# Two conditional layers on one core: table load, input rows, the place of layer 0, and five paced products

## The chip, the cores and the metric

The kernel runs on one core of a Trainium2 chip. The metric is the device time of one execution in microseconds (us), the median of several. Engines: TensorE (PE; its weight loads are listed as PEld), VectorE (DVE), ScalarE (ACT), GpSimd (POOL) and SyncE (SP), which issues all DMAs here.

## The reference

`x` is 8 items of 256 tokens by 256 features. Layer 0 is a linear layer with eight low-rank updates mixed by the item's condition; layer 1 is a gated MLP, a shared one plus the two routed experts that the condition chooses.

```python
# layer 0, added to x
out = einsum('btc,oc->bto', x, W_base) + b_base
lora = einsum('bter,eor,be->bto', einsum('btc,erc->bter', x, As), Bs, w)
x = x + out + lora * 2.0
# layer 1, added to x: for the shared MLP and, weighted, for the top two of eight experts
gelu(x @ gate) * (x @ up) @ down            # 256 -> 1024 -> 256
```

## The kernel before

Every fp32 product is made of three TensorE products of rounded parts: a value is split into `hi` (ACT copies it to fp32r, a rounded form) and `lo` (DVE subtracts `hi` from the value), and `product` (L627) adds lo\*hi, hi\*lo and hi\*hi. One such product is a weight load of 128 x 128 and a matmul of 256 columns.

Items go in four pairs (`PAIRS`). A pair has 24 steps (`STEPS`): 8 chunks of the shared MLP and 16 quarters of routed experts, in the order `KINDS` (shared, quarter, quarter, ...) or, for the first pair, `FIRST_KINDS` (shared 0 and 1, then quarters 0 and 1, shared 2, quarters 2 and 3, shared 3, ...). In step s TensorE makes the gate and up products (`gate_up`, 24 matmuls), then the down products of step s-2 (`down`, 12 matmuls). ACT makes `gelu` of the gate, the `hi` part of the weights needed two steps later (`w_hi`, from `w_raw`) and `hid_hi`; DVE makes `hid` = gelu \* up, the `lo` part of those weights (`w_lo`) and `hid_lo`. Each engine works through its list in order; semaphores hold it where an operand is not there.

Within a pair the next pair's layer 0 is made as well. Steps (L57): at `X_STEP` 3 and 4 ACT and DVE make the parts of the mixed low-rank factor (`mixed_b`) and of the next x (`x_hi`, `x_lo`), one item a step; at `LORA_STEP` 6 TensorE makes the low-rank weight (`lora`, 12 matmuls); at `W_STEP` 8 and 9 DVE adds the base weight (`w0_make`) and ACT and DVE split it (`w0_hi`, `w0_lo`); at `L0_STEP` 11 TensorE makes layer 0 (`layer0`, 24 matmuls); at `X1_STEP` 13 and 14 `x1` and its parts are made.

The start, before pair 0: TensorE runs products of zeros in bf16 (`keep_busy`), `first_lora`, seven more of them, `first_layer0` (six passes of four matmuls; ahead of the last, three more of zeros), then `keep_steady(STEADY)`: five fp32r products of parts that are there already, into `out_ps`, whose result nobody reads. Then `first_two_steps` (L752) goes in passes: shared chunk 0 with `x1_hi` of item 0, then with `x1_lo` of item 0, and so on. ACT loads the table of exponentials, makes `a_hi`, `mixed_b_hi`, the routing's exponentials (L404), `x_hi` of item 0 (L405), the Gelu table (L406), `w0_hi`, `x_hi` of item 1, and on. POOL makes the first `x_lo`s. DVE's first `w0_make` waits for `base`.

SP's list in `load_pair` (L235): the quarters' loads in order, each waiting until its buffer of four is free; the first pair's shared chunks after every second quarter (`load_shared`, which from chunk 2 on waits for an `s_lo` of DVE); the next x (`load_x`) ahead of quarter 4 (`RAW` is 4), so in the first pair behind the load of shared chunk 3.

Of the kernel before, what the change touches and what calls it, by code (L numbers as in the profile page):

```python
# [6 lines left out]
def cond_resid_kernel(nc, x, small, base_wT, experts, shared, outT, B, E):  # L7
# [16 lines left out]
    ALU, ACT, AX = mybir.AluOpType, mybir.ActivationFunctionType, mybir.AxisListType  # L24

    P = 128
    H, T = x.shape[0] // B, x.shape[1]
    KH = H // P
    ITEMS = 2
    PT = ITEMS * T  # L30
# [21 lines left out]
    RAW = 4  # L52
    SPLIT = 4
    AHEAD = 2
    TOP = 8
    WARM, WARM_LORA, WARM_X_LO, STEADY = 15, 7, 3, 5
    X_STEP, LORA_STEP, W_STEP, L0_STEP, X1_STEP = 3, 6, 8, 11, 13  # L57

    def kinds_of(it):

# [24 lines left out]
    with ctx:  # L85
# [84 lines left out]
        y_stored = [sem(f"y_stored{m}") for m in range(KH)]  # L170
        last_y_done, last_y_stored = sem("last_y_done"), sem("last_y_stored")

        x_v = x.rearrange("(b k p) t -> p (b k) t", p=P, k=KH)
        outT_v = outT.rearrange("(k p) t -> p k t", p=P)

        def out_of(it, i, m):
# [28 lines left out]
        def cols(start, n):  # L205
            return slice(start, start + n) if isinstance(start, int) else bass.ds(start, n)
# [4 lines left out]
        @block.sync  # L211
        def _(sp):
            numbers = top_e[:].rearrange("p b n -> p (b n)")

            def load_x(it):
                sp.wait_ge(x1_done, it * ITEMS)
                sp.dma_start(x_in[:].rearrange("p (n t) -> p n t", t=T),
                             x_v[:, cols(it * (ITEMS * KH), ITEMS * KH), :]).then_inc(x_loaded, 16)

            def load_first_x(i):  # L220
                sp.dma_start(x_in[:, i * IC:(i + 1) * IC].rearrange("p (k t) -> p k t", t=T),
                             x_v[:, i * KH:(i + 1) * KH, :]).then_inc(first_x_loaded[i], 16)

            def load_shared(j):
                if j >= 2:
                    sp.wait_ge(s_lo_done, 1 if j == 2 else j)
                sp.dma_start(s_raw_of(j), shared[j * P:(j + 1) * P, :]) \
                  .then_inc(second_s_loaded if j == 1 else s_loaded, 16)

            def store_y(it):  # L230
                for m in range(KH):
                    sp.wait_ge(y_done, it * KH + (m + 1))
                    sp.dma_start(outT_v[:, m, cols(it * PT, PT)], y[:, m, :]).then_inc(y_stored[m], 16)

            def load_pair(it, first=False, last=False):  # L235
                for r in range(ROUTED):
                    if r == RAW + AHEAD and not first:

                        store_y(it - 1)
                    if r == RAW and not last:  # L240
                        load_x(it + 1)
                    item, choice = r // (2 * QUARTERS), r // QUARTERS % 2
                    if r % QUARTERS == 0:
                        if first and r == 0:
                            sp.wait_ge(chosen, 1)
                        elif first and item > 0:
                            sp.wait_ge(chosen, B)
                        e = sp.value_load(numbers[0:1, cols(it * (ITEMS * TOP) + item * TOP + choice, 1)],
                                          min_val=0, max_val=E - 1)
                        row = sp.snap(e * (QUARTERS * P))  # L250
                    if not first or r >= RAW:

                        sp.wait_ge(w_lo_done, it * ROUTED + (r - RAW + 1))
                    elif r == RAW - 1:
                        sp.wait_ge(s_lo_done, 2)
                    if first and r == 0:
                        sp.dma_start(w_raw[:, 0, 0:CW], experts[bass.ds(row, P), 0:CW]) \
                          .then_inc(first_half_w_loaded, 16)
                        sp.dma_start(w_raw[:, 0, CW:QW], experts[bass.ds(row, P), CW:QW]).then_inc(w_loaded[0], 16)
                    else:  # L260
                        sp.dma_start(w_raw[:, r % RAW, :], experts[bass.ds(row + (r % QUARTERS) * P, P), :]) \
                          .then_inc(w_loaded[r % RAW], 16)
                    if first and r % PER_S == PER_S - 1 and 2 + r // PER_S < CHUNKS:
                        load_shared(2 + r // PER_S)

            sp.dma_start(small_in[:, 0:BIAS_AT], small[:, 0:BIAS_AT]).then_inc(a_loaded, 16)
            sp.dma_start(small_in[:, BIAS_AT:], small[:, BIAS_AT:]).then_inc(small_loaded, 16)
            load_first_x(0)
            sp.dma_start(base[:].rearrange("p (k n) -> p k n", k=KH), base_wT.rearrange("(k p) n -> p k n", p=P)) \
              .then_inc(base_loaded, 16)  # L270
            load_first_x(1)
            load_shared(0)
            load_shared(1)
            load_pair(0, first=True)
            with sp.Fori(1, PAIRS - 1) as it:
                load_pair(it)
            load_pair(PAIRS - 1, last=True)
            last = (PAIRS - 1) * PT
            sp.wait_ge(last_y_done, KH)
            sp.dma_start(outT_v[:, :, last:last + T], y[:, :, 0:T]).then_inc(last_y_stored, 16)  # L280
            for m in range(KH):
                sp.wait_ge(last_y_done, KH + m + 1)
                sp.dma_start(outT_v[:, m, last + T:last + PT], y[:, m, T:PT]).then_inc(last_y_stored, 16)
            for m in range(KH):
                sp.wait_ge(y_stored[m], 16 * (PAIRS - 1))
            sp.wait_ge(last_y_stored, 16 * (1 + KH))
# [16 lines left out]
        def _(act):  # L303
# [55 lines left out]
            def pair(it, first=False, last=False):  # L359
                for s, (is_shared, n) in enumerate(kinds_of(it)):  # L360
                    act.wait_ge(gate_ready, it * STEPS + (s + 1))
                    if not first or s >= 2:
                        act.wait_ge(hid_done, it * STEPS + (s - 1))
                    nc.scalar.activation(gelu[:, s % 2, :], gate_ps[s % 2][:], ACT.Gelu_apprx_tanh) \  # L364
                      .then_inc(gelu_done, 1)
                    if first and s < AHEAD:
                        if s == 0:
                            quarter_part(it, 1, known_free=True)
                    elif first and s + AHEAD < STEPS:
                        next_shared, next_n = FIRST_KINDS[s + AHEAD]  # L370
                        if next_shared:
                            shared_part(next_n)
                        else:
                            quarter_part(it, next_n, known_free=True)
                    elif is_shared:
                        pass
                    elif n + AHEAD < ROUTED:
                        quarter_part(it, n + AHEAD)
                    elif not last:
                        quarter_part(it + 1, n + AHEAD - ROUTED)  # L380
                    act.wait_ge(hid_done, it * STEPS + (s + 1))
                    if not first or s >= HB:
                        act.wait_ge(down_done, it * STEPS + (s - HB + 1))
                    nc.scalar.activation(hid_hi[:, s % HB, :], hid[:, s % 2, :], ACT.Copy).then_inc(hid_hi_done, 1)  # L384
                    if not last:
                        for i in range(ITEMS):
                            if s == X_STEP + i:
                                mixed_b_part(it + 1, i)
                                x_part(it + 1, i)
                            if s == W_STEP + i:  # L390
                                w0_part(it + 1, i)
                            if s == X1_STEP + i:
                                x1_part(it + 1, i)
# [8 lines left out]
                mixed_b_part(0, i)  # L402
            act.wait_ge(routing, 2)
            nc.scalar.activation(shifted[:], shifted[:], ACT.Exp).then_inc(shifted_exp, 1)  # L404
            x_part(0, 0)  # L405
            nc.scalar.activation(table[:, 2:3], table[:, 3:4], ACT.Gelu_apprx_tanh)  # L406
            for i in range(ITEMS):
                w0_part(0, i)
            x_part(0, 1)
# [12 lines left out]
        def _(dve):  # L422
# [122 lines left out]
            def pair(it, first=False, last=False):  # L545
                for s, (is_shared, n) in enumerate(kinds_of(it)):
# [33 lines left out]
                    if not last:  # L580
                        for i in range(ITEMS):
                            if s == X_STEP + i:
                                mixed_b_part(it + 1, i)
                                x_part(it + 1, i)
                            if s == W_STEP + i:
                                w0_make(it + 1, i)
                                w0_part(it + 1, i)
                            if s == X1_STEP + i:
# [37 lines left out]
        def _(pe):  # L626
# [240 lines left out]
                for _ in range(n):  # L867
                    nc.tensor.matmul(out_ps[0][:, 0:T], idle[:, 0:P], idle[:], start=True, stop=True)

            def keep_steady(n):  # L870
                for _ in range(n):
                    nc.tensor.matmul(out_ps[0][:, 0:T], w0_hi[:, 0, 8:8 + P], x_hi[:, 0:T], start=True, stop=True)

            pe.wait_ge(idle_set, 1)
            keep_busy(WARM)
            pe.wait_ge(a_hi_done, 1)
            first_lora()
            keep_busy(WARM_LORA)
            first_layer0()
            keep_steady(STEADY)  # L880
            pair(0, first=True)
            for it in range(1, PAIRS - 1):
                pair(it)
# [48 lines left out]
```

## Time and profile before

| what | us |
|---|---|
| three runs | 421.66, 422.0, 437.12 (median 422.0) |
| the profiled execution | 422.17 |
| its span, first to last instruction | 420.4 |
| TensorE busy in the span | 414.9 |
| VectorE busy | 281.3 |
| ScalarE busy | 229.7 |

The profiled execution's time is 1.77 us more than its span; that lies around the span. The rows are of this one execution. Times in rows count from the span's start. A row of the timeline is one instruction or a merged run of equal ones ("x4"); its first number is the start, its second the duration. TensorE's matmuls overlap: a matmul of 0.28 us starts about 0.115 us after the one before, so distance from start to start is the cost of one, not the duration.

### The profile page before, as it was taken

The page shows a single profiled execution, that of the slowest core. Times are in us where ns is not written, and L with a number is a line of the kernel's source. Part 1 is how long each engine was busy: PE and PEld are TensorE (multiplying, and loading weights), DVE is VectorE, ACT ScalarE, POOL GpSimd, SP SyncE. Part 2 cuts the span into 40 slices and gives each one's busy share as a digit, 9 for nine tenths or more (in the row PEclk, how much of TensorE's full clock was granted, in tenths as well). Part 3 has the DMA queues.
Part 4 walks back from the last instruction along what each step waited for, and adds up shares of the span by engine and source line. Part 5 has one row for each costly group of instructions (what it writes and reads, how often), then busy time and mean ns, then how long its engine had stood idle before and what let it go on. Part 6 is the DMA issues. An engine that isn't in the chain of part 4 may idle for free.

```text
span 420.4 us, 9056 instructions
## 1 busy us (share of the span) xinstructions
PE 414.9 (99%) x3630; PEld 412.8 (98%) x3630; DVE 281.3 (67%) x365; ACT 229.7 (55%) x305; POOL 3.6 (1%) x8
## 2 busy tenths in 40 slices
PE   7999999999999999999999999999999999999997
PEld 6999999999999999999999999999999999999997
DVE  5889685877587576576567847577556666655653
ACT  7746654756557445464545745356545545554441
POOL 3000000000000000000000000000000000000000
PEclk9999999999999999999999999999999999999999
DMA  7744334446544244224544323424424643242001
GB/s 248 268 163 177 140 137 189 175 164 220 201 152 169 114 151 149 72 81 151 201 151 164 117 93 130 151 76 141 147 96 143 202 151 113 113 145 82 2 0 51
DMA packets 14662, 58.79 MB, mean 140 GB/s; under 512 B 1440, under 2 KB 4512, under 8 KB 14624
## 3 DMA queue, kind: packets, MB, share of 16 engines
q1 hardware_dynamic: 14624, 58.24, 39.7%
q8 instruction: 29, 0.48, 0.5%
q14 instruction: 9, 0.07, 0.1%
HBM read 56.14 MB, written 2.10 MB: 139 GB/s over the span
## 4 chain that ended last, share of the span: by engine, by line
PE 97%; DMA 1%; SPq 0%; DVE 0%; issue 0%; ACT 0%
PE gate_ps L630 10%; PE up_ps L632 10%; PE gate_ps L632 10%; PE up_ps L630 10%; PE up_ps L631 10%; PE gate_ps L631 10%; PE out_ps L632 9%; PE out_ps L630 9%; PE out_ps L631 9%; PE l_ps L630 2%; PE l_ps L632 2%; PE l_ps L631 2%; DMA base<-base_wT 1%; PE up_ps L814 1%; PE gate_ps L814 1%; PE l_ps L684 1%
## 5 line engine op out<-in xcount | busy, mean ns | idle before, releaser
L464 DVE TENSOR_TENSOR w_lo<-w_raw,w_hi 128x1536 fp32r<-128x1536 f32 (+1 forms) x65 | 112.4, 1729 | 9.1 <-ACT w_hi L357 9.1
L364 ACT ACTIVATE gelu<-gate_ps 128x512 f32<-128x512 f32 x96 | 57.0, 594 | 88.6 <-PE gate_ps L632 87.0
L357 ACT ACTIVATE w_hi<-w_raw 128x1536 fp32r<-128x1536 f32 x63 | 93.5, 1484 | 3.8 <-PE out_ps L632 3.8
L384 ACT ACTIVATE hid_hi<-hid 128x512 fp32r<-128x512 f32 x96 | 60.5, 631 | 61.4 <-DVE hid L555 37.6
L558 DVE SCALAR_TENSOR_TENSOR hid<-gelu,route_w,up_ps 128x512 f32<-128x512 f32 x64 | 47.7, 745 | 64.6 <-PE up_ps L632 41.8
L464 DVE TENSOR_TENSOR hid_lo<-hid,hid_hi 128x512 fp32r<-128x512 f32 x96 | 66.0, 687 | 18.7 <-ACT hid_hi L384 18.7
L630 PE MATMUL gate_ps<-x_hi,w_lo 128*128 128x256 f32 x248 | 68.6, 277 | 0.4 <-issue 0.4
L631 PE MATMUL up_ps<-x_lo,w_hi 128*128 128x256 f32 x248 | 68.6, 276 | 0.0
L631 PE MATMUL gate_ps<-x_lo,w_hi 128*128 128x256 f32 x248 | 68.6, 276 | 0.0
L632 PE MATMUL gate_ps<-x_hi,w_hi 128*128 128x256 f32 x248 | 68.5, 276 | 0.0
L632 PE MATMUL up_ps<-x_hi,w_hi 128*128 128x256 f32 x248 | 68.5, 276 | 0.0
L630 PE MATMUL up_ps<-x_hi,w_lo 128*128 128x256 f32 x248 | 68.5, 276 | 0.0
L630 PE MATMUL out_ps<-hid_hi,w_lo 128*128 128x256 f32 x224 | 62.0, 277 | 0.0
L631 PE MATMUL out_ps<-hid_lo,w_hi 128*128 128x256 f32 x224 | 61.9, 276 | 0.0
L632 PE MATMUL out_ps<-hid_hi,w_hi 128*128 128x256 f32 x224 | 61.9, 276 | 0.0
L630 PEld LDWEIGHTS gate_ps<-x_hi,w_lo 128*128 128x128 f32 x248 | 46.6, 188 | 0.6 <-issue 0.6
L630 PEld LDWEIGHTS up_ps<-x_hi,w_lo 128*128 128x128 f32 x248 | 46.6, 188 | 0.0
L632 PEld LDWEIGHTS gate_ps<-x_hi,w_hi 128*128 128x128 f32 x248 | 46.6, 188 | 0.0
L631 PEld LDWEIGHTS up_ps<-x_lo,w_hi 128*128 128x128 f32 x248 | 46.6, 188 | 0.0
L632 PEld LDWEIGHTS up_ps<-x_hi,w_hi 128*128 128x128 f32 x248 | 46.6, 188 | 0.0
L631 PEld LDWEIGHTS gate_ps<-x_lo,w_hi 128*128 128x128 f32 x248 | 46.6, 188 | 0.0
L630 PEld LDWEIGHTS out_ps<-hid_hi,w_lo 128*128 128x128 f32 x224 | 42.1, 188 | 0.0
(145 smaller groups left out, 851.0 us busy)
## 6 DMA issues: line engine op xcount, KB each, us to landing
w_raw<-experts SPq DMA_DIRECT2D x63, 768.0 KB, 4.4
s_raw<-shared SPq DMA_DIRECT2D x7, 384.0 KB, 3.0
outT<-y SPq DMA_DIRECT2D x7, 256.0 KB, 2.8
x_in<-x SPq DMA_DIRECT2D x3, 512.0 KB, 5.0
w_raw<-experts SPq DMA_DIRECT2D x2, 384.0 KB, 3.4
x_in<-x SPq DMA_DIRECT2D x2, 256.0 KB, 4.1
w_raw<-shared SPq DMA_DIRECT2D x1, 384.0 KB, 5.6
base<-base_wT SPq DMA_DIRECT2D x1, 256.0 KB, 4.6
```

Of the source, the lines that this page charges most:

```text
L357: nc.scalar.activation(w_hi[:, r % SPLIT, :], w_raw[:, r % RAW, :], ACT.Copy).then_inc(w_hi_done, 1)
L364: nc.scalar.activation(gelu[:, s % 2, :], gate_ps[s % 2][:], ACT.Gelu_apprx_tanh) \
L384: nc.scalar.activation(hid_hi[:, s % HB, :], hid[:, s % 2, :], ACT.Copy).then_inc(hid_hi_done, 1)
L464: return nc.vector.tensor_tensor(out, value, hi.bitcast(F32), ALU.subtract)
L558: ins = nc.vector.scalar_tensor_tensor(hid[:, s % 2, :], gelu[:, s % 2, :], w, up_ps[s % 2][:], ALU.mult, ALU.mult)
L630: nc.tensor.matmul(out, wl, xh, start=start, stop=False, skip_group_check=items_share_bank)
L631: nc.tensor.matmul(out, wh, xl, start=False, stop=False, skip_group_check=items_share_bank)
L632: return nc.tensor.matmul(out, wh, xh, start=False, stop=stop, skip_group_check=items_share_bank)
L684: ins = nc.tensor.matmul(l0_ps[i][:, m * T:(m + 1) * T], w0_part[:, i, w], x_part[:, c], start=n == 0 and m == 0 and k == 0, stop=n == len ...
L814: ins = nc.tensor.matmul(ps[s % 2][:, out], weights[:, w], x(k)[x_part], start=number == 0 and g == 0 and k == 0, stop=number == len(passe ...
```

## The change

The Gelu table is loaded right behind the routing's exponentials, ahead of `x_hi` of item 0. The host lays out `x` and `base_wT` so that a partition's row of one item (or of the base weight) is one run of 2 KB in place of two of 1 KB; the loads are written accordingly. In the first pair SP asks for the next x ahead of quarter 3 in place of quarter 4. `LORA_STEP` goes from 6 to 5, `W_STEP` from 8 (and 9) to 5 for both items, `L0_STEP` from 11 to 7, `X1_STEP` from 13 to 9. `keep_steady` and its five products are gone.

```diff
-    WARM, WARM_LORA, WARM_X_LO, STEADY = 15, 7, 3, 5
-    X_STEP, LORA_STEP, W_STEP, L0_STEP, X1_STEP = 3, 6, 8, 11, 13
+    WARM, WARM_LORA, WARM_X_LO = 15, 7, 3
+    X_STEP, LORA_STEP, W_STEP, L0_STEP, X1_STEP = 3, 5, 5, 7, 9
...
-        x_v = x.rearrange("(b k p) t -> p (b k) t", p=P, k=KH)
+        x_v = x.rearrange("(b p) n -> p b n", p=P)
...
             def load_x(it):
                 sp.wait_ge(x1_done, it * ITEMS)
-                sp.dma_start(x_in[:].rearrange("p (n t) -> p n t", t=T),
-                             x_v[:, cols(it * (ITEMS * KH), ITEMS * KH), :]).then_inc(x_loaded, 16)
+                sp.dma_start(x_in[:].rearrange("p (i n) -> p i n", n=IC),
+                             x_v[:, cols(it * ITEMS, ITEMS), :]).then_inc(x_loaded, 16)
             def load_first_x(i):
-                sp.dma_start(x_in[:, i * IC:(i + 1) * IC].rearrange("p (k t) -> p k t", t=T),
-                             x_v[:, i * KH:(i + 1) * KH, :]).then_inc(first_x_loaded[i], 16)
+                sp.dma_start(x_in[:, i * IC:(i + 1) * IC], x_v[:, i, :]).then_inc(first_x_loaded[i], 16)
...
-                    if r == RAW and not last:
+                    if r == (RAW - 1 if first else RAW) and not last:
                         load_x(it + 1)
...
-            sp.dma_start(base[:].rearrange("p (k n) -> p k n", k=KH), base_wT.rearrange("(k p) n -> p k n", p=P)) \
-              .then_inc(base_loaded, 16)
+            sp.dma_start(base[:], base_wT).then_inc(base_loaded, 16)
...
-                            if s == W_STEP + i:
+                            if s == W_STEP:
                                 w0_part(it + 1, i)
...
             nc.scalar.activation(shifted[:], shifted[:], ACT.Exp).then_inc(shifted_exp, 1)
+            nc.scalar.activation(table[:, 2:3], table[:, 3:4], ACT.Gelu_apprx_tanh)
             x_part(0, 0)
-            nc.scalar.activation(table[:, 2:3], table[:, 3:4], ACT.Gelu_apprx_tanh)
...
-                            if s == W_STEP + i:
+                            if s == W_STEP:
                                 w0_make(it + 1, i)
                                 w0_part(it + 1, i)
...
-            def keep_steady(n):
-                for _ in range(n):
-                    nc.tensor.matmul(out_ps[0][:, 0:T], w0_hi[:, 0, 8:8 + P], x_hi[:, 0:T], start=True, stop=True)
...
             first_layer0()
-            keep_steady(STEADY)
             pair(0, first=True)
...
-        "x": a["x"].transpose(0, 2, 1).reshape(B * H, T),
+        "x": a["x"].transpose(0, 2, 1).reshape(B, K, P, T).transpose(0, 2, 1, 3).reshape(B * P, K * T),
...
-        "base_wT": a["L0_cond_W_base"].T,
+        "base_wT": a["L0_cond_W_base"].T.reshape(K, P, H).transpose(1, 0, 2).reshape(P, K * H),
```

## Rows read from the trace of the kernel before

**Rows 1.** The page: busy time by engine (share of the span), xinstructions.
```profile
PE 414.9 (99%) x3630; PEld 412.8 (98%) x3630; DVE 281.3 (67%) x365; ACT 229.7 (55%) x305; POOL 3.6 (1%) x8
```

**Rows 2.** Windows: stretch, length, busy us (xinstructions) PE PEld DVE ACT POOL, clock, DMA.
```profile
20.00:34.00 14.00, 14.00 (x121) 14.00 (x120) 11.72 (x32) 8.51 (x14) 0.00 (x0) 1.00 0.48 182
35.05:420.40 385.35, 382.42 (x3372) 382.24 (x3372) 254.07 (x298) 205.66 (x267) 0.00 (x0) 1.00 0.38 132
```

**Rows 3.** Timeline of PE behind the start: start, duration, operation [idle before it].
```profile
34.38 0.28 PE L632 MATMUL out_ps<-hid_hi,w_hi 128*128 128x256 f32 x1
35.07 0.36 PE L630 MATMUL gate_ps<-x_hi,w_lo 128*128 128x256 f32 x1 [0.41 <-issue]
...
37.89 0.28 PE L630 MATMUL out_ps<-hid_hi,s_lo 128*128 128x256 f32 x1
...
135.81 0.28 PE L630 MATMUL out_ps<-hid_hi,s_lo 128*128 128x256 f32 x1
```

**Rows 4.** Timelines of SP, ACT and DVE between 14 and 36 us.
```profile
14.04 1.45 SPq L261 DMA_DIRECT2D w_raw<-experts  x2
...
25.82 0.34 SPq L227 DMA_DIRECT2D s_raw<-shared  x1
26.20 0.43 SPq L217 DMA_DIRECT2D x_in<-x  x1
...
30.68 0.63 ACT L318 ACTIVATE x_hi<-x_in 128x512 fp32r<-128x512 f32 x1 [2.32 <-DMA x_in<-x]
...
31.35 0.69 DVE L464 TENSOR_TENSOR x_lo<-x_in,x_hi 128x512 fp32r<-128x512 f32 x1 [1.10 <-ACT x_hi L318]
...
33.21 1.76 DVE L464 TENSOR_TENSOR w_lo<-w_raw,w_hi 128x1536 fp32r<-128x1536 f32 x1 [0.57 <-ACT w_hi L357]
...
35.49 0.48 DVE L474 SCALAR_TENSOR_TENSOR mixed_b_lo<-small_in,mix,mixed_b_hi 128x256 fp32r<-128x256 f32 x1
```

**Rows 5.** Timeline of all engines at the start.
```profile
5.03 0.28 PE L655 MATMUL l_ps<-mixed_b_hi,a_hi 128*128 128x256 f32 x1
...
5.17 0.63 ACT L318 ACTIVATE x_hi<-x_in 128x512 fp32r<-128x512 f32 x1 [0.53 <-DMA x_in<-x]
...
5.82 1.28 ACT L406 ACT_TABLE_LOAD   x1
...
5.95 1.27 POOL L298 TENSOR_TENSOR x_lo<-x_in,x_hi 128x512 fp32r<-128x512 f32 x1 [1.80 <-ACT x_hi L318]
5.97 0.28 PE L661 MATMUL l_ps<-mixed_b_lo,a_hi 128*128 128x256 f32 x1
...
6.68 1.29 DVE L481 TENSOR_TENSOR w<-l_ps,base 128x512 f32<-128x512 f32 x2 [0.43 <-DMA base<-base_wT]
7.12 0.20 ACT L406 ACTIVATE table<-table 128x1 f32<-128x1 f32 x1
...
7.41 1.23 ACT L325 ACTIVATE w_hi<-w 128x512 fp32r<-128x512 f32 x2
...
8.09 0.74 PE L684 MATMUL l_ps<-x_hi,w_hi 128*128 128x256 f32 x4 [1.06 <-ACT w_hi L325]
...
8.66 0.62 PE L684 MATMUL l_ps<-x_lo,w_hi 128*128 128x256 f32 x4
...
10.03 0.62 PE L684 MATMUL l_ps<-x_hi,w_lo 128*128 128x256 f32 x4
...
11.13 0.69 DVE L464 TENSOR_TENSOR x_lo<-x,x_hi 128x512 fp32r<-128x512 f32 x1
...
11.30 0.75 PE L872 MATMUL out_ps<-x_hi,w_hi 128*128 128x256 f32 x5
...
11.88 0.40 PE L747 MATMUL gate_ps<-x_hi,s_hi 128*128 128x256 f32 x2
```

**Rows 6.** Timeline of DVE in steps 4 and 5 of the second pair.
```profile
134.92 0.48 DVE L474 SCALAR_TENSOR_TENSOR mixed_b_lo<-small_in,mix,mixed_b_hi 128x256 fp32r<-128x256 f32 x1
...
138.40 0.69 DVE L464 TENSOR_TENSOR hid_lo<-hid,hid_hi 128x512 fp32r<-128x512 f32 x1
```

More of the change, by code:

```diff
@@ L26, in cond_resid_kernel @@
     P = 128
-    H, T = x.shape[0] // B, x.shape[1]
+    H = outT.shape[0]
+    T = outT.shape[1] // B
     KH = H // P
```

## The prediction

> **What bounds the kernel now.** Read the busy times first: TensorE is busy for 99% of the span, VectorE for 67%, ScalarE for 55% [rows 1]. So a cover of VectorE's or ScalarE's work wins nothing as such; time moves only by what TensorE does or waits for. Next read how far apart its matmuls start. From the first gate product at 11.88 to the last matmul of step 5 at 34.38 the program has 192 matmuls, and (34.38 - 11.88)/191 is 117.8 ns each [rows 3, 5]. From the down products at 37.89 to those at 135.81 it has 864 (36 a step, 12 of `lora`, 24 of `layer0`), and 97.92/864 is 113.3 ns [rows 3]. The same tiles, the same shapes, and the granted clock is 1.00, its upper level of 2.4 GHz, in both stretches [rows 2]. So there are two spacings, 4.4 ns apart. The change from one to the other falls on one place: at 34.38 TensorE runs dry for step 6 and starts again at 35.07; from there the short spacing holds to the end, over some 3,370 matmuls [rows 2, 3].
>
> That is the lever of this case. 3,370 times 4.4 ns is 14.9 us, and the three runs lie at 421.66, 422.0 and 437.12: the third is 15.1 above the second, just what it costs to keep the long spacing. I read it so: a run's time hangs on which spacing TensorE falls into when it last starts again. What the rows show of restarts: behind the waits of `first_lora` the matmuls from 5.03 to 5.97 are 8 intervals in 0.94 us, long (117.5) [rows 5]; behind an idle time of 1.06 us layer 0 goes 12 matmuls from 8.66 to 10.03, short (114) [rows 5]; behind the three bf16 products ahead of layer 0's last pass, with no idle time, it is long up to 34.38; behind 0.41 us it is short [rows 3], but for, as I take it, one run of the three. Nothing of this is proved by one trace; it has the right size.
>
> **The change part by part**, against the profiled execution: span 420.4, time 422.17, so 1.77 lie around the span; the median shown is 422.0.
>
> *No paced products.* The five begin at 11.30 and the first gate product at 11.88: 0.58 us go [rows 5]. What they hid: `x1_lo` of item 0 is made from 11.13 to 11.82 [rows 5]. Without them the first pass of four matmuls (4 x 0.118) ends where `x1_lo` is still being written: from 11.30 to 11.77, while the next weight load, sent one matmul early at 11.65, must wait for 11.82 and the signal behind it. I charge 0.22 (bounds: 0.05, were only 11.77 to 11.82 lost; 0.4, with the restart that the 0.69 from 34.38 to 35.07 holds over its idle 0.41). Everything of DVE and ACT in this chain hangs on the same layer 0, so a shift of the start leaves this wait as it is. Net -0.36.
>
> *Gelu table and 2 KB rows.* Layer 0 starts at 8.09 when `w_hi` (7.41) is there, and that had two releasers at once: ACT's table work ends at 7.12 + 0.20 = 7.32, and the first of DVE's two adds, started at 6.68, ends at about 7.33 [rows 5]. ACT idled 0.53 ahead of 5.17; with the table there it runs from 4.64 to about 6.14, `x_hi` from 6.2 to 6.8, and ACT is free half a microsecond sooner. DVE's add waited 0.43 for `base` [rows 5], so that is the most that 2 KB rows can bring; how much sooner `base` lands no row shows (nothing at worst). A second cap: `x_lo` on POOL needs 1.27 and now starts about 6.9 in place of 5.95, ends 8.2, and the pass at 8.66 needs it, so at most 0.3 is won [rows 5]. I take 0.2, between 0 and 0.3.
>
> The Trainium skill ("ScalarE: Activation LUTs", section "What ACT_TABLE_LOAD costs") speaks against the move: it puts a drain of 1.38 us to each switch beside a load of 1.28. By it `x_hi` would end near 8.0, `x_lo` 1.4 later, and the second pass would come 0.8 late, a loss of about that size. The trace has the load at 1.28 and the next ACTIVATE 0.02 behind it [rows 5], so no drain follows the load here.
>
> *The next x ahead of quarter 3.* Before, SP asked for it at 26.20, since it stood behind a shared chunk that had to wait until 25.82; ACT then stood 2.32 us for it at 30.68, DVE idled 1.10 and 0.57 behind ACT, and `w_lo` of quarter 3 ended at 33.21 + 1.76 = 34.97: that is what TensorE waited for at 35.07 [rows 3, 4]. Now x goes out between the two issues from 14.04 to 15.49 [rows 4], some 13 us ahead of its use, and delays quarter 3's load by one issue and 512 KB where that too is needed only near 29. DVE's `w_lo` comes 1.67 sooner, at 33.3, and `lora`, moved ahead of step 6, puts 12 matmuls (1.4 us) in front of the need. The wait is gone: 0.69 - 0.12 = -0.57.
>
> *Layer 0 earlier.* No instruction is added; 12 + 24 matmuls a pair change place. `lora` at step 5 needs `mixed_b_lo` of item 1. In later pairs it is there at 135.40, and `lora` would start at 135.81 + 12 x 0.113 = 137.17: margin 1.8 [rows 3, 6]. In the first pair it ended at 35.97 and comes 1.67 sooner, 34.30, against item 1 of `lora` at 34.5 + 0.7 = 35.2 with the long spacing, 34.35 with the short one: just in time [rows 3, 4]. Both items' `w0` now stand behind `hid_lo` of step 5 (138.40 + 0.69): two adds of 0.65, two copies of 0.62, two subtractions of 0.69, with hand-overs about 4.0, so done near 143.1; `layer0` behind step 7 starts four blocks behind `lora` (24 + 12 + 24 + 12 matmuls, 8.2 us, from 138.5), at 146.7 [rows 3, 5, 6]. Queued behind these waits are ACT's `gelu` and DVE's `hid` of step 6, some 2 us late; step 6 of later pairs is a shared chunk with no weights to split, and TensorE next asks for that `hid` in step 8. Cost nothing; were the cover gone, a late `hid` would cost those 2 us in each of three pairs.
>
> *The spacing.* With the wait at 34.38 gone, the last restart is the one at the missing `x1_lo`, near 11.6, and no later one is in sight. Whatever TensorE falls into there it keeps. Short: the 192 matmuls up to 34.38 also gain 4.4 ns, -0.85. Long: 3,370 more lose 4.4 ns, +14.9.
>
> Sum for the short one: 420.4 - 0.36 - 0.2 - 0.57 - 0.85 = 418.4, with 1.77 around it 420.2.
>
> The skill ("TensorE: Matmul & The Clock Gate", section "Back-to-back issue gap") gives a single warm gap, columns/2.4 + 2.5, 109.2 ns for 256 columns. No stretch here has it, and two others stand side by side at one clock; by a single gap the last term would be naught and the time 421.0.
>
> **The rivals.**
> *The long spacing to the end* (the other side). Place: the restart near 11.6. It decides if matmuls are still 118 apart beyond 13 us. Price: 420.4 - 0.36 - 0.2 - 0.57 + 14.9 = 434.2, time 436.0, 3.3% over 422.0. For it: the idle time there is short, a fifth of a microsecond, like the waits of `first_lora` behind which the spacing stayed long, and it comes right behind the bf16 products that bring the long one; and the change takes away the wait that rescued the run before. Against it: in both rows with a stop of 0.41 or more it came out short, and three executions of four of before ended short.
> *The moved steps stop TensorE.* Place: `lora` of the first pair, a margin of 0.05 with the short spacing. A stop of 0.3 to 0.6 there; time 420.5 to 421, and a new draw of the spacing.
> *The early x isn't early,* or DVE's list is late for another reason: the wait of 0.57 stays and draws again; 420.4 - 0.36 - 0.2 = 419.8, time 421.6.
>
> **How the numbers follow.** Forecast (short from 11.6): 0.60. Long to the end: 0.28. Stop at `lora`, short: 0.06; x late: 0.04. A gain over 2% would need a spacing below 113 for most of the run, which no row has: 0.02. About 2% is what a measurement of this kernel can tell from no change. So faster 0.02, same 0.70, slower 0.28. The likeliest case's own range: 419.4 (no wait for `x1_lo`, the cap of 0.3 reached, 0.4 unforeseen) to 422. As slower holds over 2 in 10, the range goes from 419.2 to 437.0.
>
> **What would show it.** Right: no idle row of PE at step 6; the next x landing before 22 us; `x_hi` of item 0 starting near 6.2 behind the table; an idle row of a fifth of a microsecond at 11.6; 36 matmuls of a step in 4.08 us already at 20 us. Wrong: 4.24 us a step at 200 us (the long spacing), or idle rows at `lora` or `layer0` in any pair. If the spacing changes at a place where TensorE never stopped, my reading of the third run falls.

## The result and the profile after

The changed kernel takes 420.2 us (median of 14 runs, 420.11 to 436.17), the kernel before, in the same comparison, 423.5 (14 runs, 421.66 to 439.39). The ratio of the two is 0.9944, with a 95% interval of 0.9921 to 0.9968; it leaves out runs more than 1.5% above a kernel's fastest, and since those runs are this case's subject, their times are told below. The profiled execution has a span of 418.3 us and a time of 420.19.

The windows of the changed kernel: stretch, length, busy us (xinstructions) of PE, PEld, DVE, ACT, POOL, granted clock, DMA share, GB/s.
```profile
20.00:34.00 14.00, 14.00 (x126) 14.00 (x125) 13.39 (x36) 9.60 (x15) 0.00 (x0) 1.00 0.51 181
...
200.00:214.00 14.00, 14.00 (x126) 14.00 (x125) 9.18 (x10) 7.08 (x9) 0.00 (x0) 1.00 0.51 187
```
In 14 us TensorE now touches 126 matmuls from 20 to 34 us too, where it touched 121 before [rows 2]. A window counts those that reach over its edges, so it is a means of comparison: 126 stands for the 113.3 ns between starts, 121 for the 117.8.

The timeline of DVE and PE at the last restart:
```profile
10.85 0.69 DVE L463 TENSOR_TENSOR x_lo<-x,x_hi 128x512 fp32r<-128x512 f32 x1
...
11.04 0.41 PE L746 MATMUL gate_ps<-x_hi,s_hi 128*128 128x256 f32 x2
11.29 0.39 PE L746 MATMUL up_ps<-x_hi,s_hi 128*128 128x256 f32 x2
11.60 0.50 PE L746 MATMUL gate_ps<-x_lo,s_hi 128*128 128x256 f32 x2
11.94 0.40 PE L746 MATMUL up_ps<-x_lo,s_hi 128*128 128x256 f32 x2
```
Four matmuls reach from 11.29 to 11.94, 0.65 us where four spacings of 113.3 ns are 0.45: the stop for `x1_lo`, which ends at 11.54, cost 0.20. The view lists no idle time for it, since the durations of the matmuls cover it. The timelines of SP, ACT, DVE and PE where before had its wait for the next x:
```profile
14.13 1.68 SPq L218 DMA_DIRECT2D x_in<-x  x1
...
27.51 0.62 ACT L317 ACTIVATE x_hi<-x_in 128x512 fp32r<-128x512 f32 x1
...
30.60 1.75 DVE L463 TENSOR_TENSOR w_lo<-w_raw,w_hi 128x1536 fp32r<-128x1536 f32 x1
...
32.87 0.48 DVE L473 SCALAR_TENSOR_TENSOR mixed_b_lo<-small_in,mix,mixed_b_hi 128x256 fp32r<-128x256 f32 x1
...
33.03 0.28 PE L629 MATMUL l_ps<-mixed_b_hi,a_lo 128*128 128x256 f32 x1
...
34.28 0.28 PE L631 MATMUL l_ps<-mixed_b_hi,a_hi 128*128 128x256 f32 x1
34.39 0.28 PE L629 MATMUL gate_ps<-x_hi,w_lo 128*128 128x256 f32 x1
```
The x goes out at 14.13 in place of 26.20, `x_hi` starts with no idle time, `w_lo` of quarter 3 ends at 32.35 where before it ended at 34.97, and step 6 starts at 34.39 one spacing behind `lora`: no stop [rows 3, 4].

### The profile page after: what moved, and what is told of

Same layout as the page of the kernel before. It is cut to its first block, busy times and chain, and to the rows that moved or that the text cites. A ratio compares the mean times of both kernels' runs of the same rounds, so it can differ in the third digit from the quotient of the medians.

```text
span 418.3 us, 9046 instructions
## 1 busy us (share of the span) xinstructions
PE 413.8 (99%) x3625; PEld 411.7 (98%) x3625; DVE 281.7 (67%) x365; ACT 230.1 (55%) x305; POOL 4.0 (1%) x8
## 4 chain that ended last, share of the span: by engine, by line
PE 98%; DVE 1%; DMA 1%; ACT 0%; issue 0%; SPq 0%
PE up_ps L629 10%; PE gate_ps L629 10%; PE up_ps L630 10%; PE gate_ps L630 10%; PE gate_ps L631 10%; PE up_ps L631 10%; PE out_ps L629 9%; PE out_ps L631 9%; PE out_ps L630 9%; PE l_ps L630 2%; PE l_ps L631 2%; PE l_ps L629 2%; PE up_ps L813 1%; PE gate_ps L813 1%; PE l_ps L683 1%; PE gate_ps L746 1%
## 5 line engine op out<-in xcount | busy, mean ns | idle before, releaser
L630 PEld LDWEIGHTS out_ps<-hid_lo,w_hi 128*128 128x128 f32 x224 | 42.1, 188 | 0.0
```

Source lines behind the costliest of these rows:

```text
L630: nc.tensor.matmul(out, wh, xl, start=False, stop=False, skip_group_check=items_share_bank)
```

## The experiments

Theory A is the prediction's: there are two spacings, TensorE takes one when it last starts again and keeps it. Against it stood: a stop costs only what it lasts and the runs at 436 come from elsewhere (B), or the long spacing dies out by itself (C). After the first four kernels a sharper pair was put up: every stop draws anew and nothing else does (D), or stops always bring the short one and the bf16 products the long one (E); two of the four traces (`layer0_steps_back` and `no_paced_alone`) already speak against E. Four of the kernels undo one part of the change each: `paced_products_kept`, `layer0_steps_back`, `table_back` and `rows_of_1_KB_back`.

### x_early_alone and x_early_again

```diff
 # before.py
-                    if r == RAW and not last:
+                    if r == (RAW - 1 if first else RAW) and not last:
```


> The kernel before with one line of the change: the next x asked for ahead of quarter 3; the five paced products stay. Theory A (a spacing is taken at the last restart and kept): the stop at 34.4 us is gone and none is left behind the bf16 products, so the matmuls stay 117.8 ns apart to the end in every run: 420.4 - 0.57 + 3,370 x 0.0044 + 1.77 = 436.5 us, no run near 421. Theory B (one stop costs what it lasts, the runs at 436 come by chance from elsewhere): 421.6 us in about the share of runs that before has near 422, the rest near 436. Theory C (the long spacing dies out by itself somewhere in the run): between 422 and 436 with the place to be seen in the trace.

> x_early_alone once more, beside the one above. If the bf16 products ahead of layer 0's last pass leave the long spacing always and nothing later frees it: all runs near 436.2. If the spacing is drawn at that switch as well: some near 421.6.

Measured: 4 executions from 435.99 to 436.66 (ratio 1.0334, 1.0316 to 1.0352) and 6 more from 436.01 to 436.57. The windows and the PE timeline at step 6 of the first:
```profile
20.00:34.00 14.00, 14.00 (x121) 14.00 (x120) 13.40 (x35) 9.89 (x16) 0.00 (x0) 1.00 0.54 188
...
400.00:414.00 14.00, 14.00 (x121) 14.00 (x121) 7.92 (x9) 7.47 (x10) 0.00 (x0) 1.00 0.01 2
```
```profile
33.88 0.28 PE L632 MATMUL out_ps<-hid_hi,w_hi 128*128 128x256 f32 x1
34.00 0.28 PE L630 MATMUL gate_ps<-x_hi,w_lo 128*128 128x256 f32 x1
```
The stop of step 6 is gone, and the kernel is 3.3% slower than the runs of before near 422: 117.8 ns from the start to 400 us, at a granted clock of 1.00. This is A's number, 436.5, and it rules out B and C. It also shows that a profile with no wait in it can belong to the slower kernel. The kernel before draws between the two: over the four comparisons of this study it had 51 runs, 25 up to 422.95, 24 from 436.22, and two in between (424.96, 427.34). Against the mean of all 51, 429.5, the ten runs here (436.3) are 1.6% slower.

### paced_products_kept

```diff
 # after.py
             first_layer0()
+            keep_steady(5)
```
(`keep_steady` is defined as before)

> The changed kernel with the five paced products put back behind the first layer 0, all else as changed. Theory A: they cover the wait for x1_lo at 11.5 us, TensorE doesn't stop behind the bf16 products, and the spacing stays at 117.8 ns to the end in every run: 420.2 + 0.36 + 3,560 x 0.0044 = 436.2 us. Theory B: 0.36 us over the changed kernel, 420.6, with the same share of runs near 436.

Measured: 420.54, 420.48, 436.68, 420.4. Its windows:
```profile
200.00:214.00 14.00, 14.00 (x126) 14.00 (x125) 9.17 (x10) 7.29 (x10) 0.00 (x0) 1.00 0.54 196
```
A's 436.2 in every run is wrong: the short spacing can be there without a stop behind the bf16 products. In this trace it begins right behind the five paced products (pairs start at 11.71, 11.94, 12.17 and 12.40), where `x_early_alone` went on at the long one. The price of the five, 0.28 (420.48 against 420.2), fits the 0.36 of the sum.

### layer0_steps_back

```diff
 # after.py
-    X_STEP, LORA_STEP, W_STEP, L0_STEP, X1_STEP = 3, 5, 5, 7, 9
+    X_STEP, LORA_STEP, W_STEP, L0_STEP, X1_STEP = 3, 6, 8, 11, 13
-                            if s == W_STEP:
+                            if s == W_STEP + i:
```
(the last pair twice, on ACT and on DVE)

> The changed kernel with the steps of before (lora 6, w0 8 and 9, layer 0 at 11, x1 at 13 and 14), all else as changed. Theory A and the sum: the moved steps cost and bring nothing, 420.2 us, short spacing from 11.6 us; step 6 then asks for quarter 3's w_lo 1.4 us sooner (about 33.1 us), where w_lo ends near 32.4. Rival: the earlier lora was needed to keep step 6 from waiting; then an idle row at step 6 and up to 0.5 us more.

Measured: 420.42, 420.24, 420.1 and one of 435.98, which is the profiled one. The moved steps cost and bring nothing. Its trace has the long spacing behind the same stop at which the changed kernel's took the short:
```profile
13.00:20.00 7.00, 7.00 (x62) 7.00 (x61) 6.13 (x9) 4.95 (x8) 0.00 (x0) 1.00 0.85 302
200.00:214.00 14.00, 14.00 (x121) 14.00 (x120) 7.53 (x9) 6.92 (x9) 0.00 (x0) 1.00 0.42 147
```

### no_paced_alone

```diff
 # before.py
             first_layer0()
-            keep_steady(STEADY)
```


> The kernel before without the five paced products, all else as before. Theory A: TensorE stops at 11.6 us and again at step 6. With the short spacing from 11.6 it reaches step 6 by 0.36 + 0.85 us sooner, but the late x sets when w_lo of quarter 3 is there (34.97 - 0.36 at best), so the stop grows to about 1.4 us: 421.8 us, 0.4 under before, and the trace shows 113.3 ns from 12 us on if the first stop took the short one. Theory B: 421.8 as well, but 117.8 ns up to the stop at step 6.

Measured: 437.59, 436.36, 421.78, 421.02. The profiled execution is that of 437.59; windows, and PE at step 6:
```profile
14.00:33.00 19.00, 19.00 (x170) 19.00 (x169) 15.84 (x38) 10.90 (x16) 0.00 (x0) 1.00 0.64 222
36.00:50.00 14.00, 14.00 (x122) 14.00 (x121) 10.55 (x13) 7.76 (x11) 0.00 (x0) 1.00 0.38 142
```
```profile
33.35 0.28 PE L632 MATMUL out_ps<-hid_hi,w_hi 128*128 128x256 f32 x1
35.42 0.36 PE L630 MATMUL gate_ps<-x_hi,w_lo 128*128 128x256 f32 x1 [1.80 <-issue]
```
The short spacing up to 33 us (170 in 19 us), then an idle time of 1.80, then the long one: a stop can take the short spacing away as well as bring it, and this one did so though it was the longest so far. The stop grew to 1.95 us (35.42 - 33.35 less a spacing), more than the 1.4 expected, since x still came late.

### twelve_stops

```diff
 # after.py, gate_up
+                if s in (12, 16, 20):
+                    pe.wait_ge(hid_lo_done, it * STEPS + s)
```


> The changed kernel with twelve stops of TensorE put in: ahead of steps 12, 16 and 20 of each pair it also waits for hid_lo of the step before, 1 to 2 us each, some 20 us in all (about 440 us with the short spacing throughout). Theory D (each stop draws the spacing anew, and nothing else does): the trace has both spacings, each constant between two stops, changing at some of the twelve and at no other place. Theory E (a stop of this length always brings the short one, the long is left from the bf16 products): 113.3 ns behind every stop. Theory F (the spacing drifts by itself): changes between stops.

Measured: 465.78, 462.55, 465.83. Windows between its stops, and TensorE's waits:
```profile
72.00:84.00 12.00, 12.00 (x104) 12.00 (x104) 7.25 (x9) 6.51 (x9) 0.00 (x0) 1.00 0.13 36
...
110.00:124.00 14.00, 14.00 (x126) 14.00 (x125) 9.58 (x10) 7.30 (x10) 0.00 (x0) 1.00 0.45 152
...
297.00:310.00 13.00, 13.00 (x117) 13.00 (x116) 8.02 (x9) 6.45 (x8) 0.00 (x0) 1.00 0.25 78
310.50:328.00 17.50, 16.64 (x141) 16.47 (x140) 8.56 (x10) 8.67 (x11) 0.00 (x0) 1.00 0.32 112
312.00:326.00 14.00, 14.00 (x121) 14.00 (x120) 7.42 (x8) 6.47 (x9) 0.00 (x0) 1.00 0.33 112
340.00:354.00 14.00, 14.00 (x121) 14.00 (x120) 8.10 (x10) 7.07 (x9) 0.00 (x0) 1.00 0.41 150
...
422.00:436.00 14.00, 14.00 (x126) 14.00 (x125) 7.42 (x8) 7.45 (x10) 0.00 (x0) 1.00 0.01 2
445.00:459.00 14.00, 14.00 (x121) 14.00 (x120) 6.43 (x9) 4.32 (x7) 0.00 (x0) 1.00 0.00 1
```
```profile
PE gate_ps L629 <- DVE hid_lo L463: 25.9, 12, 4.4
```
One execution has both spacings, each constant from one stop to the next (104 in 12 us is the long one, 117 in 13 the short). Of the twelve stops four left the long one, ahead of 72, 312, 340 and 445 us; eight the short. That is D for stops, and E falls. One rival is left for some of the stops: behind seven of the twelve the granted clock fell to half for a while, so that there the return of the clock could have drawn the spacing. It isn't needed for the change from short to long at the stop ahead of 312 us, where the clock is 1.00 throughout (the window from 310.50 takes in the whole stop). The 25 us over the expected 440 have another cause, below.

### no_zeros_in_layer0 and one_longer_stop

```diff
 # after.py, no_zeros_in_layer0
-    WARM, WARM_LORA, WARM_X_LO = 15, 7, 3
+    WARM, WARM_LORA, WARM_X_LO = 15, 7, 0
 # after.py, one_longer_stop
                 pe.wait_ge(x1_hi_done, 1)
+                pe.wait_ge(x1_lo_done, 1)
                 one_pass(0, s_hi_of(0), x_hi_of(0), 0, True, False)
-                pe.wait_ge(x1_lo_done, 1)
```


> The changed kernel without the three bf16 products ahead of layer 0's last pass. TensorE then waits there for x_lo of item 1 (about 0.2 us) and again at 11.6 us. Theory D: 420.2 us, and runs near 436 in about the share of the changed kernel (3 of 14). Theory E: no bf16 product within 4 us of the first gate product, so the spacing is short in every run, 420.2.

> The changed kernel where the first gate pass waits for x1_lo of item 0 as well, so that the stop behind layer 0 is one of about 0.55 us from 10.95 to 11.6 in place of 0.2 us behind the first four matmuls. Those four then come later: 420.2 + 4 x 0.114 = 420.7 us. Theory D: runs near 436.5 as often as with the short stop. Theory E: none.

Measured: without the three bf16 products 420.08 to 420.66 five times and 435.85 once; with the longer stop 420.61, 420.84, 436.56, 436.96. E asked for no long run in either. The times of the short runs are those expected.

### table_back and rows_of_1_KB_back

```diff
 # after.py, table_back
-            nc.scalar.activation(table[:, 2:3], table[:, 3:4], ACT.Gelu_apprx_tanh)
             x_part(0, 0)
+            nc.scalar.activation(table[:, 2:3], table[:, 3:4], ACT.Gelu_apprx_tanh)
```
`rows_of_1_KB_back` undoes every line on `x_v`, `load_x`, `load_first_x`, `base` and the host's two arrays.

> The changed kernel with the Gelu table behind x_hi of item 0 again, as before. ACT is then free for w_hi at about 7.35 in place of 6.86, so layer 0 starts at 8.0 in place of 7.54; its second pass no longer waits for x_lo (8.17 with the change, 8.6 here). From the sum: 0.2 to 0.45 us over the changed kernel, 420.4 to 420.7 in the runs with the short spacing. Rival: x_lo of item 0 on POOL is the bound, and the table order brings nothing: 420.2.

> The changed kernel with x and base in two rows of 1 KB a partition and item again, as before. base then lands near 6.6 us in place of 6.1, DVE's first add starts near 6.7 in place of 6.15, w_hi near 7.4 in place of 6.86; the cap by POOL's x_lo (8.11) falls away: 0.2 to 0.5 us over the changed kernel, 420.4 to 420.7 in runs with the short spacing. Rival: the landing of base doesn't hang on the rows, 420.2.

Measured: with the table back 435.79, 435.82, 435.64 and 420.13; with rows of 1 KB four of 420.09 to 420.33 and 435.8, 436.16. Neither gave the loss that the sum made of it. The start of the changed kernel, then of `table_back`:
```profile
6.15 1.27 DVE L480 TENSOR_TENSOR w<-l_ps,base 128x512 f32<-128x512 f32 x2
...
6.84 1.27 POOL L297 TENSOR_TENSOR x_lo<-x_in,x_hi 128x512 fp32r<-128x512 f32 x1 [2.73 <-ACT x_hi L317]
...
7.52 1.75 DVE L463 TENSOR_TENSOR w_lo<-w,w_hi 128x512 fp32r<-128x512 f32 x2
7.54 0.74 PE L683 MATMUL l_ps<-x_hi,w_hi 128*128 128x256 f32 x4 [0.55 <-ACT w_hi L324]
...
8.17 0.74 PE L683 MATMUL l_ps<-x_lo,w_hi 128*128 128x256 f32 x4
...
8.69 1.73 POOL L297 TENSOR_TENSOR x_lo<-x_in,x_hi 128x512 fp32r<-128x512 f32 x1 [0.57 <-ACT x_hi L317]
```
```profile
7.59 1.29 DVE L463 TENSOR_TENSOR w_lo<-w,w_hi 128x512 fp32r<-128x512 f32 x2
7.61 0.74 PE L683 MATMUL l_ps<-x_hi,w_hi 128*128 128x256 f32 x4 [0.54 <-ACT w_hi L324]
...
8.75 1.29 POOL L297 TENSOR_TENSOR x_lo<-x_in,x_hi 128x512 fp32r<-128x512 f32 x1 [1.57 <-ACT x_hi L317]
...
10.81 0.43 PE L746 MATMUL gate_ps<-x_hi,s_hi 128*128 128x256 f32 x2
```
With the table in its old place layer 0 starts as early (7.61), and the first gate product comes at 10.81 in place of 11.04 (11.03 to 11.07 in the traces of `layer0_steps_back`, `no_zeros_in_layer0`, `rows_of_1_KB_back` and `after_with_offset_products`, which have the table in its new place and no paced products). The times don't settle whether this 0.23 is gained to the end: at the short spacing there is a single run, 420.13, within the changed kernel's 420.11 to 420.44; at the long one the middle of three is 435.79 against 436.10, but `no_zeros_in_layer0` and `rows_of_1_KB_back` had 435.85 and 435.8 there as well.

### after_with_offset_products and x_early_with_offset_products

```diff
 # pair, behind the down products, in after.py and in x_early_alone
+                    if first and s in (2, 3, 4):
+                        for _ in range(2):
+                            nc.tensor.matmul(l0_ps[0][:, 0:T], s_hi[:, 0, 8:8 + P], x1_chunk(x1_hi, 0, 0, 0),
+                                             start=True, stop=True)
```


> The changed kernel with six products more, two each behind steps 2, 3 and 4 of the first pair, whose stationary tile starts 8 columns off a tile's start (as in the five paced products) and whose result nobody reads. Short spacing: 420.2 + 6 x 0.118 = 420.9 us. If such a product frees TensorE of the long spacing and the short one stands it, no run lies near 437. If it draws anew either way, the share near 437 stays what it was (3 of 14). If it does nothing to a spacing once taken, the same share as well, and the spacing in the trace is the same ahead of 18 us and behind 30 us.

> x_early_alone (the kernel before with the next x asked for ahead of quarter 3; all four executions had the long spacing) with the same six products. If a spacing once taken holds until TensorE stops: 436.2 + 0.7 = 436.9 us in every run. If such products free it: some or all runs near 420.4 - 0.57 + 0.71 - 0.2 + 1.77 = 422.1, and the trace changes from 117.8 to 113.3 ns between 18 and 30 us, with no idle row of PE.

Measured: the changed kernel with them 420.82 to 421.25 in 8 of 8 executions (median 420.89; ratio to before 0.9971, 0.9958 to 0.9983), x_early with them 421.24 to 421.91 in 12 of 12, where without them all 10 lay at 436. The median of the twelve, 421.48, is 0.6 under the 422.1 expected; layer 0 starts at 7.60 in this trace where that sum has the 8.09 of before. The windows of the latter, and PE at the first two (L862):
```profile
13.00:20.00 7.00, 7.00 (x62) 7.00 (x61) 5.76 (x8) 4.58 (x8) 0.00 (x0) 1.00 0.83 272
23.00:34.00 11.00, 11.00 (x99) 11.00 (x98) 10.43 (x17) 8.68 (x13) 0.00 (x0) 1.00 0.54 180
200.00:214.00 14.00, 14.00 (x126) 14.00 (x125) 8.72 (x10) 7.99 (x10) 0.00 (x0) 1.00 0.57 193
```
```profile
21.17 0.28 PE L632 MATMUL out_ps<-hid_hi,s_hi 128*128 128x256 f32 x1
21.29 0.40 PE L862 MATMUL l_ps<-x_hi,s_hi 128*128 128x256 f32 x2
21.52 0.40 PE L814 MATMUL gate_ps<-x_hi,w_hi 128*128 128x256 f32 x2
21.76 0.39 PE L814 MATMUL up_ps<-x_hi,w_hi 128*128 128x256 f32 x2
21.99 0.39 PE L814 MATMUL gate_ps<-x_hi,w_hi 128*128 128x256 f32 x2
22.21 0.39 PE L814 MATMUL up_ps<-x_hi,w_hi 128*128 128x256 f32 x2
```
At the long spacing two starts lie 0.236 apart; behind the first two products the pairs are 0.24, 0.23, 0.22 and then 0.227 apart on average to the end, with no idle row. So D's "nothing else does" falls too: the spacing also changes under these products, at a place where TensorE never stopped. In these 20 executions it always ended short. The twelve against ten show that the products do it; the eight alone would not, since at 3 long runs in 14 eight short ones come by chance about once in seven. That it is the start of the stationary tile off the common place is not shown: no kernel here has six products more without the offset. Over all its runs, those at 436 among them, the changed kernel has a mean of 423.6 (14 runs) and this version one of 421.0 (8 runs): it gives up 0.7 us for not drawing the long spacing. That is the lowest mean of the kernels run here, from 8 runs.

## Why the prediction was right

The sum came out to the tenth, but its smallest term, table and rows, did so by luck. The range, 419.2 to 437.0, takes in both spacings, so it says little that the median lies in it; what bears the forecast out is that the runs lie at the two times that it gave and nowhere between.

*The spacing* (-0.85 for the short one, taken at the restart near 11.6, or +14.9) is what decided: 11 of the changed kernel's 14 runs lie from 420.11 to 420.44 and three from 436.03 to 436.17, the forecast's 420.2 and the rival's 436.0. The size in the reading of before's third run holds: one kernel gives both spacings, and a run at the longer one is the rival, measured (the traces of `layer0_steps_back`, 435.98, and `table_back` have 117.8 ns to the end; of before itself none near 437 was traced). What was wrong is the way to it. I took the choice to be a kernel's, with 0.60 and 0.28; it is drawn in each execution, so that the median came out at the short side with 11 draws of 14. And "whatever TensorE falls into there it keeps" holds through the profiled runs of the changed kernel and of `x_early_alone`, but not against the offset products: they change the spacing where TensorE never stopped, so by the prediction's own last sign its reading, that all hangs on the last restart, falls. That a stop of 0.41 or more comes out short is refuted by the 1.80 of `no_paced_alone`.

*The early x* (-0.57): the wait is gone, and this is the case's trap: done alone it left all ten runs at the long spacing. `w_lo` ended 2.62 sooner (34.97 to 32.35) where 1.67 was counted, since DVE was earlier by then as well (the `w_lo` ahead of it starts at 26.73 in place of 27.49).

*No paced products* (-0.58 and +0.22): right; 0.20 was measured for the stop, and 0.28 for the net in `paced_products_kept`, where the sum has 0.36.

*Layer 0 earlier* (nothing): right. The tightest place was as named: `mixed_b_lo` ends at 33.35, and item 1 of `lora` starts six products behind 33.03, at 33.71; the margin was 0.36 where I had 0.05. The rival "the moved steps stop TensorE" did not occur.

*Table and 2 KB rows* (-0.2): the size is luck. The first gate product moved by 0.84, of which the paced products are 0.58, so 0.26 are left; but they are the difference of two things that the term had wrong, the lateness of `base` and the price of the table's place. The load of `base`, its KB and its us from issue to landing, in before, `x_early_alone` and after:
```profile
base<-base_wT SPq DMA_DIRECT2D x1, 256.0 KB, 4.6
base<-base_wT SPq DMA_DIRECT2D x1, 256.0 KB, 3.5
base<-base_wT SPq DMA_DIRECT2D x1, 256.0 KB, 3.4
```
The 0.43 of idle time [rows 5] is not in every execution: `x_early_alone`, in rows of 1 KB too, starts its first add at 6.20 against 6.15 in the changed kernel. Of the six traces with rows of 1 KB three have `base` late, 4.4 to 4.6 (before, `no_paced_alone`, `x_early_again`), and three not, 3.3 to 3.7; all eight with rows of 2 KB have 3.3 to 3.5. By these counts the longer rows may well rid the kernel of the late executions, but it isn't shown: with rows of 1 KB back, one trace and six times have no loss. Where `base` is in time, the table's new place is a loss of 0.23 at the first gate product (10.81 in `table_back`): `x_hi` and POOL's `x_lo` come later, the pass at 8.17 waits for them, and `w_lo` and `x_lo` now run at the same time and slow each other.

That last I had not looked for. Two `w_lo`s of DVE take 1.75 us together beside POOL's `x_lo` and 1.29 without it; POOL's `x_lo` 1.73 against 1.29. The Trainium skill ("SBUF — State Buffer", section "Who interferes with whom") says that a VectorE instruction with two SBUF inputs contends with a GpSimd instruction that reads SBUF. The trace agrees.

The Trainium skill ("TensorE: Matmul & The Clock Gate", section "Back-to-back issue gap") gives the 109.2 ns for 256 columns as the gap of an isolated matmul, and says that in a stream of weight loads and matmuls both set the spacing; the prediction left that condition out. The trace agrees so far as no window of fp32r products has 109.2; they have one of two others.

What stays open: what makes the two spacings, and why `x_early_alone` draws the long one every time (10 of 10) where before has it in 24 of 51 runs and the changed kernel in 3 of 14 (between these last two chance alone could make the difference). The five paced products of before too have a stationary tile 8 columns off, and behind them `x_early_alone` was long every time while `paced_products_kept` was short in three runs of four; so the offset alone doesn't decide. The two runs of before at 424.96 and 427.34 may have changed part-way; no trace of them exists, and for the second a mean granted clock of 0.992 is on record, so part of its excess may be the clock's.

## What to carry to other kernels

Where the same kernel has runs some per cent apart, measure the distance from matmul start to matmul start in both and in several stretches before looking for a wait: here 4.4 ns, invisible in busy shares, outweighed every wait in the profile by ten. Taking a stop out of TensorE's list can keep it in the longer spacing; test such an edit over many runs. Six products off the common tile start, at 0.7 us, kept two kernels here at the short one; elsewhere that is a thing to try and not a rule. And read the landing of a DMA from several executions before it enters a sum: here `base` came late in some and in time in others.

## What the runs showed of the hardware

Two spacings of fp32r products of 128 x 128 by 256 columns, 113.3 and 117.8 ns, at one granted clock of 1.00 (2.4 GHz), each constant for hundreds of us.

The granted clock of `twelve_stops` is 0.97 on the mean. Windows ahead of and behind one of its longer stops, and the PE row of that stop:
```profile
60.00:64.50 4.50, 1.80 (x16) 1.60 (x15) 3.81 (x7) 2.38 (x4) 0.00 (x0) 1.00 0.00 0
64.50:71.30 6.80, 5.84 (x27) 5.84 (x28) 1.16 (x3) 2.07 (x3) 0.00 (x0) 0.50 0.76 289
```
```profile
65.46 0.58 PE L629 MATMUL gate_ps<-x_hi,w_lo 128*128 128x256 f32 x1 [3.66 <-DVE hid_lo L463]
```
Behind an idle time of 3.66 us TensorE ran at half its clock (1.2 GHz) from 64.5 to 71.3: 27 matmuls in the stretch. Six further stretches of 3.4 us at half clock follow behind other stops. The seven hold 128 matmuls at 213 ns in place of 113, an estimated 13 us; the stops took 25.9 in place of the 20 expected, and the long spacing between stops, over some 970 matmuls, adds about 4. Together that is 23 of the 26 us over the expected 440. The 1.80 of `no_paced_alone` left the clock at 1.00.

SP's issue of the early x took 1.68 us (the row at 14.13 in the section on the result) where that of before took 0.43 [rows 4]; quarter 3 went out behind it, with no one waiting.
